# Second feed-forward layer: eight groups in a row, order of gates, exponentials and turns changed

### What does this kernel compute?

```python
def _mole(x, W, b, A, Bm, Rw):
    gates = softmax(einsum('bsd,de->bse', x, Rw), axis=-1)
    base = einsum('bsd,dh->bsh', x, W) + b
    z = einsum('bsd,edr->ebsr', x, A)
    zg = z * transpose(gates, (2, 0, 1))[..., None]
    lora = einsum('ebsr,erh->bsh', zg, Bm)
    return base + SCALING * lora
h = relu(_mole(x, W1, b1, A1, B1, R1))
return _mole(h, W2, b2, A2, B2, R2)
...
x = x + tanh(g_ffn[1]) * _L1_ffn_ref(_layernorm(x), ...)
```

### Which lines change?

The loop becomes eight groups written out, and the chain of VectorE steps uses one semaphore in place of two. At the start, the first two `base` blocks move ahead of the second group's layer-norm turn, and VectorE normalises the second group ahead of the first gates. In each group VectorE takes the layer norm of t+2 ahead of the first gates of t+1; ScalarE takes both exponentials ahead of the copy of the first turned tile; TensorE's second low-rank product of group t moves behind `lora(0)` and `lora(1)` of group t+1.

```diff
--- before.py
+++ after.py
@@ -1126,7 +1126,6 @@
 
         s_const = sem("zg_const_ready")
         s_chain = sem("dve_step")
-        s_first = sem("first_dve_step")
         s_z = sem("z_in_psum")
         s_shift = sem("logits_shifted")
         s_exp = sem("gates_exp")
@@ -1139,6 +1138,9 @@
         r_y = Ring(sem("y_in_psum"), 1)
         r_out = Ring(sem("x_updated"), 1)
 
+        def second(t):
+            return 2 * t + 2 if t + 1 < NG else 2 * t + 1
+
         block = ctx.enter_context(nc.Block())
 
         @block.tensor
@@ -1174,17 +1176,24 @@
                   .then_inc(s_h, 1)
 
             first_z(0, 0)
+            base(0, 0, 0)
+            base(0, 0, 1)
             ln_transpose(k, pe, 1, bankX)
             turn_zg(0)
-            base(0, 0, 0)
-            base(0, 0, 1)
-
-            def body(t, par, more, chain):
-
-
-                r_zTs.wait_done(pe, 2 * t)
+
+            def second_lora(t):
+                r_zTs.wait_done(pe, second(t))
+                for c in range(GS):
+                    ins = pe.matmul(bankR[:, seq(c)], zgT[1][:, seq(c)], k.w["l1f_b2"][:, :], start=True, stop=True)
+                ins.then_inc(r_lora.sem, 1)
+
+            for t in range(NG):
+                par, more = t % 2, t + 1 < NG
+                r_zTs.wait_done(pe, max(2 * t - 1, 0))
                 lora(0)
                 lora(1)
+                if t >= 1:
+                    second_lora(t - 1)
                 base(t, par, 2)
                 lora(2)
                 base(t, par, 3).then_inc(k.r_xnT_used.sem, 1)
@@ -1200,18 +1209,12 @@
                 ins.then_inc(r_y.sem, 1)
                 if more:
                     turn_zg(2 * t + 1)
-                    if not isinstance(t, int):
+                    if t + 2 < NG:
                         ln_transpose(k, pe, t + 2, bankX)
                     base(t + 1, 1 - par, 0)
                     base(t + 1, 1 - par, 1)
-                second = 2 * t + 1 + more
-                turn_zg(second)
-                r_zTs.wait_done(pe, second)
-                for c in range(GS):
-                    ins = pe.matmul(bankR[:, seq(c)], zgT[1][:, seq(c)], k.w["l1f_b2"][:, :], start=True, stop=True)
-                ins.then_inc(r_lora.sem, 1)
-
-            groups(pe, body)
+                turn_zg(second(t))
+            second_lora(NG - 1)
 
         @block.scalar
         def _(act):
@@ -1221,28 +1224,32 @@
             act.wait_ge(s_const, 3)
             ln_evacuate(k, act, 0, 0, bankX)
 
-            def gates(unit, which):
+            def weights_exp(unit):
                 act.wait_ge(s_shift, unit + 1)
                 act.activation(expd[:, :, :], shifted[:, :, :], ACT.Exp).then_inc(s_exp, 1)
+
+            def keep_zg(unit, which):
                 r_zT.wait_done(act, unit)
                 act.activation(zgT[which][0:ZW, :], bankZT[0:ZW, :], ACT.Copy).then_inc(r_zTs.sem, 1)
 
-            gates(0, 0)
+            weights_exp(0)
             ln_evacuate(k, act, 1, 1, bankX)
-
-            def body(t, par, more, chain):
+            keep_zg(0, 0)
+
+            for t in range(NG):
                 r_y.wait_free(act, t)
                 for n in range(NHB):
                     act.wait_ge(s_h, t * NHB + n + 1)
                     act.activation(hT[:, n, :], bankH[n % 2][:, :], ACT.Relu).then_inc(r_h.sem, 1)
-                if more:
-                    gates(2 * t + 1, 0)
-                if not isinstance(t, int):
-                    ln_evacuate(k, act, t + 2, par, bankX)
+                if t + 1 < NG:
+                    weights_exp(2 * t + 1)
+                weights_exp(second(t))
+                if t + 1 < NG:
+                    keep_zg(2 * t + 1, 0)
+                if t + 2 < NG:
+                    ln_evacuate(k, act, t + 2, t % 2, bankX)
                 r_lora.wait_free(act, t)
-                gates(2 * t + 1 + more, 1)
-
-            groups(act, body)
+                keep_zg(second(t), 1)
 
         @block.gpsimd
         def _(pool):
@@ -1250,7 +1257,8 @@
             pool.memset(zgT[1][:, :], 0.0).then_inc(s_const, 1)
             ln_rstd(k, pool, 0)
             ln_rstd(k, pool, 1)
-            groups(pool, lambda t, par, more, chain: ln_rstd(k, pool, t + 2) if not isinstance(t, int) else None)
+            for g in range(2, NG):
+                ln_rstd(k, pool, g)
 
         @block.vector
         def _(dve):
@@ -1288,18 +1296,18 @@
                 gates(unit, chain, zview[:, :, NZ:NZL],
                       [zview[:, :, 0:NZ].rearrange("p c (e r) -> p c e r", e=NE1)])
 
-            first_gates(0, 0, Chain(dve, s_first, 0, 0))
+            chain = Chain(dve, s_chain, 0, 0)
             ln_stats(k, dve, 1)
             ln_apply(k, dve, 1)
-
-            def body(t, par, more, chain):
-                if more:
-                    first_gates(t + 1, 2 * t + 1, chain)
-                if not isinstance(t, int):
+            first_gates(0, 0, chain)
+            for t in range(NG):
+                if t + 2 < NG:
                     ln_stats(k, dve, t + 2)
                     ln_apply(k, dve, t + 2)
+                if t + 1 < NG:
+                    first_gates(t + 1, 2 * t + 1, chain)
                 r_y.wait_done(dve, t)
-                gates(2 * t + 1 + more, chain, yview[:, :, :, P + NZ:WY],
+                gates(second(t), chain, yview[:, :, :, P + NZ:WY],
                       [yview[:, a, :, P:P + NZ].rearrange("p c (e r) -> p c e r", e=NE1) for a in range(2)])
                 for a in range(2):
                     xs = k.x_sb[:, bass.ds((t * GS + 2 * a) * P, 2 * P)].rearrange("p (c d) -> p c d", c=2)
@@ -1309,8 +1317,6 @@
                 xs = k.x_sb[:, bass.ds(t * T, T)]
                 dve.scalar_tensor_tensor(xs, bankR[:, :], k.tanh_g[:, 5:6], xs, ALU.mult, ALU.add)\
                    .then_inc(r_out.sem, 1)
-
-            groups(dve, body, s_chain, (22, 17))
 
 
 NE2 = 8
```

### What did one profiled run look like?

One profiled execution on the slowest core, in us unless ns is written; L12 is line 12 of the kernel. 1 busy time (PEld: TensorE's weight loads), 2 busy tenths in 40 slices (PEclk: granted clock), 3 DMA queues, 4 the chain that ended last, 5 costly groups with the idle time before them and its releaser, 6 DMA issues. The chain is left out here.

```text
span 1546.6 us, 26139 instructions
## 1 busy us (share of the span) xinstructions
PE 1350.3 (87%) x8993; PEld 851.9 (55%) x8993; DVE 866.3 (56%) x2550; ACT 544.6 (35%) x1291; POOL 422.5 (27%) x729
## 2 busy tenths in 40 slices
PE   4899896995899867987897696889999999999998
PEld 2577672552678754654786595554434434444443
DVE  5577645875577642342485563774554645545435
ACT  2366665652477652222573241440110101101011
POOL 4787501101777410000255333720000000000000
PEclk8799997996699987998698797799999999999999
DMA  6767640002667719200010123130130230312300
GB/s 183 186 155 159 151 106 0 1 1 60 169 172 178 146 46 419 110 0 21 15 37 28 54 70 138 43 118 35 76 116 7 110 110 8 116 39 78 117 0 14
DMA packets 73569, 138.85 MB, mean 90 GB/s; under 512 B 13430, under 2 KB 53878, under 8 KB 63718
## 3 DMA queue, kind: packets, MB, share of 16 engines
q1 hardware_dynamic: 66886, 129.71, 28.4%
q0 software_dynamic: 3296, 6.76, 1.4%
q10 hardware_dynamic: 3264, 0.79, 0.3%
HBM read 95.15 MB, written 41.09 MB: 88 GB/s over the span
## 5 line engine op out<-in xcount | busy, mean ns | idle before, releaser
L2767 DVE TENSOR_TENSOR l3f_weighted_T<-l3f_w_e,l3f_xnT 128x512 f32<-128x512 f32 x128 | 88.3, 691 | 116.6 <-PE psum L2346 108.6
L2346 PE MATMUL psum<-l3f_weighted_T,w_l3f_q 128*128 128x512 f32 x256 | 132.9, 601 | 10.3 <-DVE l3f_weighted_T L2767 8.5
L2346 PE MATMUL psum<-l3f_weighted_T,w_l3f_k 128*128 128x512 f32 x256 | 130.7, 592 | 0.0
L2346 PE MATMUL psum<-l3f_weighted_T,w_l3f_v 128*128 128x512 f32 x256 | 130.7, 592 | 0.0
L2355 PE MATMUL psum<-l3f_weighted_T,w_l3f_o 128*128 128x512 f32 x256 | 124.3, 624 | 1.7 <-DVE l3f_weighted_T L2767 1.7
L2767 DVE TENSOR_TENSOR l3f_weighted_T<-l3f_w_e,l3f_oT 128x512 f32<-128x512 f32 x128 | 88.4, 692 | 57.2 <-PE psum L2355 29.6
L707 DVE TENSOR_REDUCE l1x_minus_max<-psum 128x4 f32<-128x512 f32 x128 | 84.6, 686 | 59.4 <-PE psum L360 58.6
L707 DVE TENSOR_REDUCE l0x_minus_max<-psum 128x4 f32<-128x512 f32 x128 | 84.0, 685 | 38.0 <-PE psum L360 37.3
L111 POOL TENSOR_TENSOR l3f_ln_rstd<-l3f_ln_mean_var,eps 128x4 f32<-128x4 f32 x8 | 1.9, 242 | 331.0 <-DVE l3f_ln_mean_var L104 331.0
L2355 PEld LDWEIGHTS psum<-l3f_weighted_T,w_l3f_o 128*128 128x128 f32 x256 | 39.3, 188 | 82.8 <-DVE l3f_weighted_T L2767 78.1
L2346 PEld LDWEIGHTS psum<-l3f_weighted_T,w_l3f_v 128*128 128x128 f32 x256 | 48.6, 190 | 61.2 <-issue 61.2
(11 more groups left out here) (487 smaller groups left out, 2949.7 us busy)
## 6 DMA issues: line engine op xcount, KB each, us to landing
l3f_w_e<-l3f_weights_scratch SPq DMA_DIRECT2D x32, 1024.0 KB, 4.8
sorted_x<-zeros SPq DMA_DIRECT2D x1, 16896.0 KB, 54.3
l0x_k_stack<-l0x_k_scratch SPq DMA_DIRECT2D x48, 192.0 KB
l0x_q_stack<-l0x_q_scratch SPq DMA_DIRECT2D x48, 192.0 KB
l1x_k_stack<-l1x_k_scratch SPq DMA_DIRECT2D x48, 192.0 KB
l1x_q_stack<-l1x_q_scratch SPq DMA_DIRECT2D x48, 192.0 KB
w_l2f_w<-in_l2f_w SPq DMA_DIRECT2D x2, 2048.0 KB, 10.7
l0x_k_scratch<-l0x_k_parts SPq DMA_DIRECT2D x16, 192.0 KB, 5.8
```

What stands on the lines that cost most here:

```text
L2346: ins = pe.matmul(bank[:, :], w[name][:, e, :], xe[:, e % 2, :], start=(e == 0), stop=(e == NE3 - 1))
L2767: dve.tensor_tensor(xe[:, e % 2, :], wE[:, g % 2, e, :], src, ALU.mult).then_inc(s_xe, 1)
```

### How fast was the old version?

| what | value |
|---|---|
| time, median of 3 runs | 1549.94 us (1547.2 to 1556.53) |
| the profiled execution: time, span | 1548.64 us, 1546.6 us |
| this layer's stretch in the trace | about 578 to 730 us |
| TensorE, VectorE, ScalarE busy in these 152 us | 125.32, 51.19, 35.78 us |
| granted TensorE clock, 578 to 612 / 612 to 713 / 713 to 730 us | 0.74 / 1.00 / 0.87 |
| share of time in which DMA engines moved data, 578 to 629 / from 629 us | 1.00 or a little over / 0.01 or less |

### What was predicted before the run?

TensorE was taken to bound the layer. Waits of 11.8 us, 2.5 us for the emptied pipeline and some 4.5 us at the start gave 18.8 us, counted as 18: 1532 us, range 1526 to 1541 us.

### What happened to the run time?

Run time went down by 1.3%.

| | before | after |
|---|---|---|
| time, median | 1548.57 us (1544.32 to 1556.53, 4 runs) | 1527.67 us (1518.56 to 1539.66, 4 runs) |
| ratio to before | 1 | 0.9867, 95% interval 0.9828 to 0.9905 |
| profiled execution: time, span | 1548.64, 1546.6 us | 1524.77, 1523.0 us |
| TensorE busy, whole span | 1350.3 us (87%) | 1348.1 us (89%) |

What follows compares the result with a forecast made beforehand.

Steps and rivals of the forecast that it cites:

- three short waits in each group: TensorE waits for the normalised tile of t+2, the second gated z and ScalarE's copy of the turned z; group 16.80 us.
- 11.8 us of waits to be saved: TensorE's three waits over the groups, without the layer's ends: 4.6, 4.7 and 2.5 us.
- 2.5 us more for the matmul pipeline: In the groups, each wait also empties TensorE's matmul pipeline; 2.5 us given for that, an estimate.
- The first lora 4.5 us earlier: Layer's start: second group's norm fits into VectorE's wait of 3.87 us and a little more; base blocks run during gates.
- The end of the layer stays as it is: At the layer's end no change was expected, and no other layer was to change.
- The strongest rival: Eight written-out groups stall TensorE on instruction loading, two us or more in each; gain eaten, about 1552 us.
- The predicted 1532 us: Whole kernel's forecast time, range 1526 to 1541 us; chance 0.67 of being faster by over 1%.
- 18 were counted: Gain in the changed layer: waits, pipeline and start sum to 18.8 us, of which 18 were counted.
- lora blocks at the low clock: At the layer's start, the gain of some 4.5 us would be less if lora then starts at the low clock.

### Why was the prediction right?

The main cause of the 1.3% is that TensorE, which this layer's matmuls keep busy in a fixed order, no longer waits inside a group: a group fell from 16.80 to 14.33 us, with the amount of matmul work unchanged and a granted clock of 1.00 before and after. That is 16.44 of the 22.24 us by which the layer fell, from 152.73 to 130.49 us; 5.05 us come from the earlier first lora, and 0.75 us from the layer's end.

Four moves share it, each measured by undoing it alone in the changed kernel. Between the first lora and the last group's second product, putting the second low-rank product back to its group's end cost 8.09 us, the layer norm back behind the first gates 5.55 us, the second exponential back behind the two copies 3.13 us: together 16.77 us, where the two kernels differ by 16.44. With the old start put back alone the first lora came 5.13 us later. Writing the loop out, with nothing else changed, took 0.58 us off the layer, 0.36 of it in the groups. So the parts add up to the whole within 0.7 us.

Point by point:

- **TensorE bounds the layer, with three short waits in each group** (for the normalised tile of the group after next, for the second gated z, for ScalarE's copy of the turned z): right. After the change none of the three is left between groups, and TensorE's rows show it busy for 17.00 of the 17.00 us from 629 to 646, where it was 15.22 before.
- **11.8 us of waits to be saved, and 2.5 us more for the matmul pipeline that each wait empties**: the mechanism was right, the size too small. The groups lost 16.44 us where the sum had 14.3. The undersized term is the 2.5 us, an estimate for which no row was given: about 0.12 us for each of some 20 waits. With each move undone alone, 0.73 us of idle time ahead of the second low-rank product cost a group 1.16 us, 0.71 us ahead of the turn of the normalised tile 0.93 us, 0.28 us ahead of the second turn 0.45 us, so 0.43, 0.22 and 0.17 us beyond the idle time. Some 0.17 us of each is overlap that a wait loses. With no wait, TensorE's next step starts 0.43 us after the second turn, whose row is 0.60 us long; with the wait it starts 0.60 + 0.73 = 1.33 us after it. (The ends of these rows are modelled; the starts alone say that 0.73 us of idle time put the next step off by 0.90 us.) For the product, a further 0.15 us is another wait, which the prediction did not see: without the product between them, the next base block has to wait for the relu that empties its bank.
- **The first lora 4.5 us earlier, because the second group's norm moves ahead of the first gates and the base blocks run under them**: right, 5.05 us (18.50 to 13.45 us into the layer). With the old start put back alone the first lora came at 18.58 us and the layer took 135.28 us.
- **The end of the layer stays as it is**: it was 0.75 us shorter, though no edit changed the order of work there, and over all kernels of this study that stretch took between 10.56 and 11.55 us. Most of it is the last second low-rank product, 2.08 us long before, all at a granted clock of 0.50, and 1.41 us after, the first half of it at 1.00. Why the clock fell sooner in one execution than in another is open.
- **The strongest rival, that the code of eight groups written out stalls TensorE while the DMA engines are full**: did not happen. With the loop written out alone a group took 16.78 us, and the time was 1546.74 us against 1545.02 us (ratio 0.998 to 1.004).
- **The predicted 1532 us** was 4.3 us above the measured 1527.67 us. It took 18 us off 1549.94 us; the median of the kernel before came to 1548.57 us with a fourth run, and the whole time fell by 20.9 us. The layer alone gained 22.24 us where 18 were counted: 2.1 us more from the waits, 0.55 from the start, 0.75 from the end, and 0.8 that the sum had been rounded down by. That the whole time came as near as it did is in part luck, since the rest of the kernel varies by 10 us from one execution to another; the measured ratio allows 15 to 27 us of gain.

The Trainium skill, "TensorE: Matmul & The Clock Gate", section "Step-by-step: what each phase is for", says that in a stream the drain of one matmul overlaps the next one's fill. By that a wait breaks more than its idle time, and the trace agrees: 0.73 us idle put the next step off by 0.90 us. The same page, "Architectural detail: the array is 16× 32×32, not 1× 128×128", calls ScalarE's queue strictly first in, first out. The trace agrees here too: with ScalarE's old order its exponential, whose input was ready at 644.00 us, started at 645.03 us, behind two copies that did not need it.

### What carries over to other kernels?

When one engine runs a fixed order of short steps, list its waits inside one period, and find for each an independent step that can stand in front of the dependent one; what such waits give back adds up as long as the waits are separate, and is more than their idle time (here 0.93 us a group for a wait of 0.71 us). Measure parts of a few microseconds by the distance between the same instruction in neighbouring periods, not by the whole time: here a kernel with one gain of 3 us undone looked a little faster in its whole time (1523.32 us against 1524.77 us). And a step that covers one wait may cover a second one, as the product did with the copy and the relu, so undo it alone before it is priced.

### What did the runs show of the hardware that was not expected?

- The loop cost next to nothing: in the kernel before, the distance between two groups' first turns was 16.79 to 17.04 us, written out 16.77 to 16.79 us, and the whole layer differed by 0.58 us.
- Outside the changed layer the same instructions took between 1388.1 and 1398.3 us in eight profiled executions. The layer began between 575.0 and 584.2 us after the start. Why is open; it was not tried.
- At the layer's start TensorE's granted clock is 0.50, so 1.2 GHz: a half of a base block takes 0.85 us there and 0.43 us at 1.00 (2.4 GHz). In the kernel before, TensorE idled 5.60 us between first z and the second group's turn and then worked; the granted clock was 0.50 up to 595 us, 0.62 from 595 to 596 and 1.00 from 596, so it rose just ahead of the first lora, some 18 us into the layer. After, TensorE worked from first z on; the granted clock was 0.51 from 591 to 592 us and 1.00 from 592, so it rose some 12 us into the layer, again ahead of the first lora at 13.45 us, whose steps took 0.53 and then 0.43 us. The earlier start was not paid for with lora blocks at the low clock, which the prediction had left open.
